# A decoder layer on one core: constants, feed-forward weight rounding and self-attention issue orders moved

## The edit

The masks and identities are made by GpSimd inside the self-attention block, and TensorE waits for them (`made`) only ahead of the first score. The ones in `kst` and `v`, formerly GpSimd's, are written by VectorE. `W_in` is loaded behind the second batch's input and rounded by VectorE after its first projection step; `W_out` and the biases are loaded at the end of self-attention and rounded by VectorE at the start of cross-attention, ahead of its wait for the constants. The feed-forward preparation keeps the transposes and the global maximum, and ScalarE runs one Gelu there. The four issue orders of self-attention are replaced; in SyncE's step the `xb` load comes ahead of the `xT` load.

```diff
-SELF_PE = """s q0 s s q1 e s e s e k0 e s e s k1 s s e wo e e pv e s s e e pv s e s pv s e e v nm pv"""
-SELF_ACT = """q0 e e e q1 e e k0 p2q k1 e e e e p2k e e e ln e e nm"""
-SELF_DVE = """s tb s q0 s norm s s q1 s s t2 s s k0 y k1 s s ta s s s xo v"""
-SELF_POOL = """resid m m m m m p3q m m m p3k m m neg"""
+SELF_PE = """s s q0 s q1 e e s s e k0 e s e s k1 s e s wo e e s s e e pv e s pv s e s pv e e v nm pv"""
+SELF_ACT = """q0 e e q1 e k0 e e p2q e k1 e e e p2k e e ln e e e nm"""
+SELF_DVE = """s s tb s q0 norm s s q1 s s t2 k0 s s k1 y s s s s s ta xo v"""
+SELF_POOL = """resid m m m p3q m m m m m p3k m neg m"""
...
@@ self-attention, SyncE
             def step(ahead, new, front, attend, end):
+                if attend is not None:
+                    t = attend
+                    lone_wait(sp, ready, n_const, (y_ready, t.count(1, -2)))
+                    sp.dma_start(xb[t.slot][:], x_in[t.n].rearrange("(t p) e -> p t e", p=P)).then_inc(xb_loaded[t.slot], 16)
                 if ahead is not None:
...
                     sp.dma_start(xT[a.slot][:], xT_in[a.n].rearrange("k p c -> p k c")).then_inc(xT_loaded[a.slot], 16)
-                if attend is not None:
...
+                    if whole_batch(a) == 1:
+                        ffn.load_w1(sp, ffn_in[0])
...
             run_thirds(sp, nb, step, -3)
+            ffn.load_w2(sp, ffn_in[1], ffn_in[2], ffn_in[3])
...
@@ GpSimd
-            for i in range(3):
-                nc.gpsimd.memset(kst[i][srows:P, :, :], 1.0).then_inc(ones_set, 1)
-                pool.wait_ge(ones_set, 2 * i + 1)
-                nc.gpsimd.memset(v[i][:, :, :, dh:dh + 1], 1.0).then_inc(ones_set, 1)
-                pool.wait_ge(ones_set, 2 * i + 2)
+            n_made = make_masks(nc, pool, made, ident_f, ident_b, mask0, mask1, mask2, sq)
...
@@ TensorE
             pe.wait_ge(ready, n_const)
-            pe.wait_ge(ones_set, 6)
-            pe.wait_ge(banks_set, 2)
...
                 if u == 0:
+                    if whole_batch(b) == 0:
+                        pe.wait_ge(made, N_MADE)
...
@@ VectorE
-            dve.wait_ge(ready, n_const)
-            dve.wait_ge(ones_set, 6)
             for i in range(2):
                 nc.vector.memset(o_bank[i][:], 0.0).then_inc(banks_set, 1)
+            for i in range(3):
+                nc.vector.memset(kst[i][srows:P, :, :], 1.0).then_inc(ones_set, 1)
+                nc.vector.memset(v[i][:, :, :, dh:dh + 1], 1.0).then_inc(ones_set, 1)
+            dve.wait_ge(ones_set, 6)
+            dve.wait_ge(ready, n_const)
...
+                if new is not None and whole_batch(new) == 0:
+                    ffn.round_w1(dve)
...
@@ cross-attention, VectorE
+            for i in range(2):
+                nc.vector.memset(o_bank[i][:], 0.0).then_inc(banks_set, 1)
+            ffn.round_w2(dve)
             dve.wait_ge(ready, n_const)
             dve.wait_ge(ones_set, 6)
-            for i in range(2):
-                nc.vector.memset(o_bank[i][:], 0.0).then_inc(banks_set, 1)
...
+    def round_w2(self, dve):
+        nc, fj, done, w = self.nc, self.fj, self.w2_step, self.w2
+        dve.wait_ge(self.w2_loaded, 48)
+        self.scales(dve, w, done)
+        nc.vector.reciprocal(self.step2[:], self.sc[:]).then_inc(done, 1)
+        for j in range(fj):
+            nc.vector.tensor_scalar(w[:, j, :], w[:, j, :], self.sc[:, j:j + 1], ROUND, ALU.mult, ALU.add).then_inc(done, 1)
+        for j in range(fj):
+            dve.wait_ge(done, 6 + j)
+            nc.vector.tensor_scalar(w[:, j, :], w[:, j, :], ROUND, 127.0, ALU.subtract, ALU.min).then_inc(done, 1)
+        for j in range(fj):
+            dve.wait_ge(done, 6 + fj + j)
+            nc.vector.tensor_scalar(w[:, j, :], w[:, j, :], -128.0, self.step2[:, j:j + 1], ALU.max, ALU.mult).then_inc(done, 1)
...
@@ feed-forward preparation, VectorE and ScalarE
+                dve.wait_ge(ffn.w2_step, 5 + 3 * fj)
+                then(nc.vector.tensor_reduce(amax[:, 0:1], peak[:], AX.X, ALU.max))
+                for k in range(dk):
+                    dve.wait_ge(turned, k + 1)
+                    then(nc.vector.tensor_copy(w1i[:, k, :], banks[k][:].bitcast(BF16)[:, 0:dff]))
+                dve.wait_ge(spread, 1)
...
+                act.wait_ge(ffn.w2_loaded, 48)
+                nc.scalar.activation(warm[:], b1[:], ACT.Gelu).then_inc(warmed, 1)
```

More of the change, by code:

```diff
@@ L73, in count, with whole_batch @@
         return self.n * per_batch + k
+def whole_batch(b):
+    return b.n if isinstance(b.turn, int) else None
 def run_thirds(engine, n_batches, step, first=-2):
@@ L92, in run_thirds @@
         whole(s)
+N_MADE = 17
 E_ORDER = (0, 1, 8, 2, 9, 3, 4, 10, 5, 11, 6, 7, 12, 13)
@@ L122, in unit, with self_attention @@
     return 1, 3 * (u - 8), min(3, 16 - 3 * (u - 8)), 164
-def self_attention(nc, nb, d, heads, xT_in, x_in, weights, x_out, ident_f, ident_b, mask0, mask1, mask2):
+def self_attention(nc, nb, d, heads, xT_in, x_in, weights, x_out, ident_f, ident_b, mask0, mask1, mask2, made, ffn, ffn_in):
     wqk, wv, wo, bqk, bv, bo = weights
@@ L242, in step @@
                     sp.dma_start(xT[a.slot][:], xT_in[a.n].rearrange("k p c -> p k c")).then_inc(xT_loaded[a.slot], 16)
[L243 to L245 removed]
+                    if whole_batch(a) == 1:
+                        ffn.load_w1(sp, ffn_in[0])
                 if new is not None:
                     b = new
[L248 to L254 removed]
+                    lone_wait(sp, ready, n_const, (p1_ready, b.count(4, 2)), (st_done, b.count(units, -2 * units)))
+                    stack(b, 0, 0)
+                    lone_wait(sp, ready, n_const, (p2_ready, b.count(2, 1)))
+                    stack(b, 0, 1)
+                    lone_wait(sp, ready, n_const, (p3_ready, b.count(2, 1)))
+                    stack(b, 0, 2)
+                    lone_wait(sp, ready, n_const, (p1_ready, b.count(4, 4)))
+                    stack(b, 1, 0)
+                    lone_wait(sp, ready, n_const, (p2_ready, b.count(2, 2)))
+                    stack(b, 1, 1)
+                    lone_wait(sp, ready, n_const, (p3_ready, b.count(2, 2)))
+                    stack(b, 1, 2)
                 if end is not None:
@@ L366, in scores_exp @@
                 if e == 0:
+                    if whole_batch(b) == 0:
+                        pe.wait_ge(ones_set, 6)
+                        pe.wait_ge(banks_set, 2)
                     pe.wait_ge(nm_loaded[b.slot], (b.turn + 1) * 16)
@@ L587, in run_stages, with cross_attention @@
         whole(s)
-def cross_attention(nc, nb, skv, d, heads, x_in, cT_in, weights, x_out, xT_out, ident_f, ident_b, peak):
+def cross_attention(nc, nb, skv, d, heads, x_in, cT_in, weights, x_out, xT_out, ident_f, ident_b, peak, ffn):
     wq, wk, wv, wo, bqk, bv, bo = weights
@@ L1048, in _, with make_masks, then @@
             run_stages(dve, nb, step)
+def make_masks(nc, pool, made, ident_f, ident_b, mask0, mask1, mask2, s):
+    half, n_global = 32, 4
+    n = [0]
+    def then(ins):
+        n[0] += 1
+        ins.then_inc(made, 1)
+        pool.wait_ge(made, n[0])
+    for m in (ident_b, ident_f):
+        then(nc.gpsimd.memset(m[:], 0.0))
+        then(nc.gpsimd.affine_select(out=m[:], in_=m[:], compare_op=ALU.not_equal, fill=1.0, base=0,
+                                     pattern=[[-1, P]], channel_multiplier=1))
+    for m, heads_in, cols, apart in ((mask0, 2, s, 4), (mask1, 3, 164, -32), (mask2, 3, 164, -4)):
+        then(nc.gpsimd.memset(m[:], 0.0))
+        then(nc.gpsimd.affine_select(out=m[:], in_=m[:], compare_op=ALU.is_ge, fill=MASKED, base=half - apart,
+                                     pattern=[[0, heads_in], [-1, cols]], channel_multiplier=1))
+        then(nc.gpsimd.affine_select(out=m[:], in_=m[:], compare_op=ALU.is_ge, fill=MASKED, base=half + apart,
+                                     pattern=[[0, heads_in], [1, cols]], channel_multiplier=-1))
+        first = 0 if m is mask2 else cols - n_global
+        then(nc.gpsimd.memset(m[:, :, first:first + n_global], 0.0))
+    then(nc.gpsimd.memset(mask0[0:n_global, :, :], 0.0))
+    return n[0]
@@ new lines, with __init__, load_w1, load_w2 @@
+class Rounding:
+    def __init__(self, nc, sb, sb_short, sem, dff, d, nchunk):
+        self.nc, self.fj = nc, dff // P
+        fj, dk = self.fj, d // P
+        self.w1i = sb("w1i", [P, dk, dff], BF16)
+        self.w2 = sb("w2q", [P, fj, d])
+        self.b1 = sb("b1", [P, fj])
+        self.b2 = sb("b2", [P, d])
+        self.step1 = sb("step1", [P, fj])
+        self.step2 = sb("step2", [P, fj])
+        self.gain = sb("gain", [P, fj])
+        self.amax = sb("amax", [P, 4])
+        self.hmax = sb("hmax", [P, nchunk, fj // 2])
+        self.gather = sb("gather", [P, 4])
+        self.warm = sb("warm", [P, fj])
+        self.w1 = sb_short("w1", [P, fj, d])
+        self.w1b = sb_short("w1b", [P, fj, d], BF16)
+        self.a1 = sb_short("a1", [P, fj])
+        self.sc = sb_short("sc", [P, fj])
+        self.w1_loaded = sem("w1_loaded")
```

(132 more changed lines are left out.)

23 lines of the change are left out of this document (10 added, 13 removed).

## What the kernel has to compute

```python
def mask(i, j):                      # self-attention
    return (abs(i - j) <= 32) | (i < 4) | (j < 4)

def quantize_w8_per(w, axis):
    amax = jnp.clip(jnp.max(jnp.abs(w), axis=axis, keepdims=True), 1e-08, None)
    scale = 127.0 / amax
    return jnp.clip(jnp.round(w * scale), -128.0, 127.0) / scale

def ffn(x, W_in, b_in, W_out, b_out):
    hidden = gelu(quantize_a16(x) @ quantize_w8_per(W_in, 0) + b_in)
    return quantize_a16(hidden) @ quantize_w8_per(W_out, 1) + b_out

x = layernorm(x + self_attention(x))
x = layernorm(x + cross_attention(x, ctx))
x = layernorm(x + ffn(x))
```

## The kernel as it stood

| what | value |
|---|---|
| time, median of three | 3126.82 us |
| profiled execution: time, span | 3132.34 us, 3130.6 us |
| PE busy | 2787.5 us, 89% |
| DVE busy | 2478.2 us, 79% |
| ACT busy | 1720.1 us, 55% |
| POOL busy | 1335.0 us, 43% |
| self-attention steady stretch, 120 to 1350 us | 1230 us, of which PE busy 1159.31, DVE 980.36, POOL 769.71, ACT 620.69; granted clock 1.00, DMA share 0.69 |

### One profiled run, no edit

One profiled execution on the slowest core, in us unless ns is written; L12 is line 12 of the kernel. 1 busy time (PEld: TensorE's weight loads), 2 busy tenths in 40 slices (PEclk: granted clock), 3 DMA queues, 4 the chain that ended last, 5 costly groups with the idle time before them and its releaser, 6 DMA issues. The chain is left out here.

```text
span 3130.6 us, 77290 instructions
## 1 busy us (share of the span) xinstructions
PE 2787.5 (89%) x21650; PEld 1950.6 (62%) x21714; DVE 2478.2 (79%) x5422; ACT 1720.1 (55%) x3331; POOL 1335.0 (43%) x2306
## 2 busy tenths in 40 slices
PE   4999999999999999995788888888884899899998
PEld 3666666666666666663566666665662344788887
DVE  2787787877877778784799999999996788577776
ACT  2454454544545445452577767777762688444444
POOL 4666665666656666563222223222220444112111
PEclk8999999999999999997899999999996899999999
DMA  5666767767667676662777778778772687555554
GB/s 85 112 112 111 112 111 112 111 111 112 111 110 111 111 111 109 113 107 60 131 154 151 153 153 153 151 154 155 151 145 64 238 305 295 195 188 181 201 185 144
DMA packets 377425, 444.53 MB, mean 142 GB/s; under 512 B 87440, under 2 KB 303632, under 8 KB 377360
## 3 DMA queue, kind: packets, MB, share of 16 engines
q1 hardware_dynamic: 377360, 443.73, 66.6%
HBM read 146.81 MB, written 117.44 MB: 84 GB/s over the span
## 5 line engine op out<-in xcount | busy, mean ns | idle before, releaser
L458 ACT ACTIVATE probs<-bank 128x512 f32<-128x512 f32 (+2 forms) x896 | 488.6, 569 | 418.1 <-PE bank L376 412.8
L503 DVE TENSOR_REDUCE negmax<-bank 128x2 f32<-128x512 f32 (+2 forms) x896 | 553.5, 645 | 154.4 <-PE bank L354 152.2
L1430 PE MATMUL bank_f<-w2q,hq 128*128 128x256 f32 x2048 | 443.7, 380 | 6.9 <-ACT hq L1445 6.9
L1430 PEld LDWEIGHTS bank_f<-w2q,hq 128*128 128x128 f32 x2048 | 390.1, 191 | 60.4 <-ACT hq L1445 7.2
L354 PE MATMUL bank<-kst,qst 96*128 96x256 bf16 (+1 forms) x2048 | 333.1, 253 | 58.0 <-DMA kst<-part2k 52.6
L302 POOL TENSOR_SCALAR_AFFINE_SELECT probs<-probs 124x438 f32<-124x438 f32 (+1 forms) x640 | 347.6, 543 | 78.5
L350 PE MATMUL bank<-mask,ident_b 128*128 128x512 bf16 (+2 forms) x832 | 307.1, 369 | 34.5 <-DVE negmax L503 16.5
L376 PE MATMUL bank<-qst,kst 99*128 99x256 bf16 (+1 forms) x2048 | 317.2, 254 | 3.6 <-DMA qst<-nmT 2.6
L986 DVE TENSOR_REDUCE negmax<-bank 128x4 f32<-128x480 f32 x512 | 311.8, 650 | 9.8 <-PE bank L802 8.8
L932 ACT ACTIVATE probs<-bank 120x512 f32<-120x512 f32 x512 | 284.1, 593 | 50.6 <-PE bank L813 47.0
L335 PE MATMUL bank<-xT,w_qk 128*128 128x260 f32 x1024 | 272.3, 389 | 23.3 <-DVE bank L479 23.1
(11 more groups left out here) (170 smaller groups left out, 5233.1 us busy)
## 6 DMA issues: line engine op xcount, KB each, us to landing
hidden_scratch<-hid SPq DMA_DIRECT2D x96, 512.0 KB, 2.7
back<-hidden_scratch SPq DMA_DIRECT2D x96, 512.0 KB, 5.2
x_scratch<-xo SPq DMA_DIRECT2D x128, 256.0 KB, 2.2
qst<-part0q SPq DMA_DIRECT2D x192, 130.0 KB, 3.9
kst<-part0k SPq DMA_DIRECT2D x192, 130.0 KB, 4.4
qst<-part0q SPq DMA_DIRECT2D x192, 128.0 KB, 3.8
xT<-in_xT SPq DMA_DIRECT2D x64, 260.0 KB, 2.8
qst<-part1q SPq DMA_DIRECT2D x128, 130.0 KB, 4.4
```

Source lines behind the costliest of these rows:

```text
L458: nc.scalar.activation(probs[u][:], e_bank[i % 2][:, 0:nh * cols], ACT.Exp, scale=float(dh) ** -0.5).then_inc(probs_ready, 1)
L503: nc.vector.tensor_reduce(negmax[:, t, h0:h0 + nh], s_bank[i % 2][:, 0:nh * cols].rearrange("p (h k) -> p h k", k=cols), AX.X, ALU.max, ne ...
L1430: last = nc.tensor.matmul(banks[2 + c.parity][:, t * d:(t + 1) * d], hq[j % 2][:, i, t * P:(t + 1) * P], w2q[:, 2 * j + i, :], start=(j + ...
```

## A guess before measuring

The self-attention loop was taken as bound by TensorE, busy 1159 of 1230 us. From 3126.82 us, fixed parts summing to 38 us and 22 us in the loop came off, giving 3067 us, range 3035 to 3096.

## Measured

The edit saved 2.5% of the run time.

The changed kernel takes 3048.15 us (3044.46 to 3050.72, three runs) against 3126.82 us. The ratio is 0.9746, 95% interval 0.9724 to 0.9768, 78.7 us less.

What follows compares the result with a forecast made beforehand.

Steps and rivals of the forecast that it cites:

- The start: Before the first projection: masks made beside the loads bring it from 23.06 to near 11.5 us, removing about 11 us.
- the rounding of W_in: At the start: its load and rounding land in idle time while batch 0 is stacked and cost nothing.
- The feed-forward preparation: Block before the first feed-forward input load: some 6 of 37.6 us stay, removing about 31 us.
- The rounding of W_out: Moved to the start of cross-attention: VectorE free near 1480 us, against first projection read at 1476.67; 4 us given back.
- The loop: Self-attention steady loop: VectorE's earlier second k rest shortens the last-k wait, 0.35 us a batch, 22 us over 61 batches.
- The counter-case: Self-attention loop: new orders misplace VectorE and ScalarE work, 0.75 us a step, 46 us, giving 3135 us; slower given 0.04.

## Looking back

### Why the prediction was right in sign and size, and where its steps missed

The forecast was 3067 us with a range from 3035 to 3096; measured were 3048.15 us, and the direction and the range held. It forecast a gain of 60 us and 78.7 us came. The main cause of the measured outcome is two terms of about the same size: the self-attention step became 0.66 us shorter (21.80 to 21.15 us, 41 us over 63 steps), because TensorE no longer waits for the last part of k at its head (44.6 us between 300 and 1300 us, then none; all its waits there fell from 57.6 to 24.7 us); and the feed-forward preparation shrank from 37.6 to 4.5 us (33 us). The start gave 10 us more, and the passage to cross-attention took back 2 us.

That the number held so well is in part luck. In the loop the forecast missed two effects of opposite sign: the new issue orders gain 60 us by themselves, not 22, and a collision of VectorE and GpSimd, told below, takes about 19 us of it back. With that collision removed in either of two ways the kernel takes 3031.34 or 3024.17 us, below the range.

**The start, forecast at 11 us.** 10.0 us came, by the mark that ends the first batch's maxima. The first projection was forecast at 11.5 us and ran at 12.29 us, held by the load of its own input; before, the loads' own time could not be seen, as the ones written by GpSimd ended later. That the rounding of W_in would be hidden was right: VectorE did it from 22.04 to 30.2 us, and TensorE waited for the last k stack until 32.31 us, 7.8 us from its issue against 8.5 us before.

**The feed-forward preparation, forecast at 31 us.** 33.0 us came, from the global maximum to the first input load. What stays was put at 6 us and measured 4.5 us: TensorE's 16 transposes (1.87 us) and the copies start with the block, and only the chain of the maximum comes behind them.

**The rounding of W_out, forecast to give back 4 us.** It gave back 0.8 us, and 1.1 us more went at the end of self-attention, where SyncE now issues three loads. The load was forecast to land 2 us into the cross-attention block; VectorE began to round 1.1 us into it, behind a clearing of banks, without a wait on it, and the rounding took 10.4 us where 11 were assumed. So it ended 11.5 us into the block, against the 10.7 us at which VectorE used to get its first work. By its own figures the forecast came to less than 4 us too: a load landing near 1468 us and 11 us of rounding end at 1479 us, 2 to 3 us behind the 1476.67 us at which VectorE had read its first projection.

**The loop, forecast at 0.35 us a batch, 22 us.** This is the step that failed, in its size and in the part of the change that it credited. 0.66 us and 41 us came. The wait that it named, for the last part of k, was the right one, and it went altogether. For the cause the forecast named one word, VectorE's second k rest ahead of the layernorm sums, which would bring the last k part forward. With that word alone put back the kernel lost only 0.14 us a step (0.9763 of before for 0.9746): the rest moved by 3.05 us, and ScalarE, which reads it after three more exponentials, moved by 0.55 us; the last k part was issued 0.08 us later and the wait stayed away. What the four orders do as a whole is larger than the forecast and larger than the result: put alone into the kernel before they took the step from 21.80 to 20.85 us, 60 us in all (ratio 0.9812, with every other stage as before).

**What gave part of it back, and was not in the forecast at all.** The change also loads the residual's input ahead of the next batch's input. With the new orders, that puts GpSimd's sum of residual and bias (1.27 us) on top of VectorE's normalization of the heads' output, and the pair of instructions took 1.87 us for 0.76 in one step and 0.85 us for 0.42 each on average. What VectorE does behind it in the step came later, the row maxima too: TensorE waited 16.1 us in a thousand for them, and not at all with the loads put back. With only the loads put back in their old order the kernel took 3031.34 us (0.9674 of before), and with the load kept early but the sum moved behind GpSimd's first mask 3024.17 us (0.9656). So the change as made leaves 17 us (the step, 0.27 us by 63) to 28 us (0.9746 less 0.9656 of 3126.82) on the table. The kernel before already showed where to look: the mean of that instruction was 700 ns and its least 418.

The Trainium skill, in "SBUF — State Buffer", section "Who interferes with whom", says that a VectorE instruction with two SBUF inputs contends with a GpSimd instruction that reads SBUF, that this is an exclusive lock, and that the order of issue decides who waits. The traces agree, both ways. Where GpSimd's sum started first, the normalization took up to 1540 ns for 418, 1.1 us more, most of the 1.27 us that the sum lasts. Where the normalization started first, it kept its 418 to 426 ns, and the sum took up to 1546 ns.

**How the wait went.** The runs show two ways. First, the places: the old orders let GpSimd make the third q part only after five masks, 12.02 us into the step, and SyncE's fixed order holds every k stack behind it. With GpSimd's sum moved behind its first mask in the old orders, all of it slipped, the wait rose from 44.6 to 69.6 us a thousand and the kernel took 3158.08 us. With everything changed but the orders (in the loop, the two loads swapped) the third q part moved up by 0.64 us and the wait fell to 32.5 us. Second, the spacing, which is the larger share in the changed kernel: against the end of the step the last k stack is issued only 0.2 us sooner than before (4.11 and 3.94 us ahead of it), but it lands in 4.3 us where it took 5.4 us, as the first k stacks are issued earlier and lie further ahead of it. With the third q part put back behind five masks in the changed kernel, the last k stack was issued at 17.10 us instead of 17.04 us but took 5.2 us instead of 4.3 us to land, and 13.7 us of wait came back; the step grew by 0.13 us, 8 us of time, which is near what two executions of one kernel can differ by.

What stays open is how the 0.95 us of the orders divides among their words. The two words put back are worth 0.13 and 0.14 us in the changed kernel, and neither was tried by itself in the old orders; the rest lies in TensorE's and ScalarE's orders and in the other moved words, which were not tried one by one. Part of it is the collision, which the old orders have (a mean of 700 ns) and the new orders alone do not (422 ns); its price in the old orders was not measured by itself.

The counter-case, a step longer by 0.75 us and 3135 us, did not come about with the new orders. That a word in a worse place can lengthen the step is shown in the old orders, where GpSimd's sum behind its first mask made it 0.45 us longer.

### What to carry to other kernels

In a pipeline with fixed orders per engine, look for the in-order queue that the awaited tile comes through, and ask what the first item held in it waits for: a late q part held all of k here. Before a load is moved up, look at which work it starts sooner and on what it then falls; an instruction whose longest time is several times its least is where to look. Measure the halves of a change apart: here one was worth 59 us, the other 63, and both together 79. A forecast that holds by its total can still have a large gain and a loss in it that it didn't see.

### What the runs showed that was not expected

- The part of the change outside the orders, in the loop the swap of two loads, shortened the step by 0.37 us with the old orders; with the new ones the swap lengthened it by 0.27 us.
- A transfer of 130 KB issued at the same place in the step landed in 4.3 or in 5.2 us (medians), by how closely the stacks ahead of it were issued.
- When GpSimd's sum and VectorE's normalization met, only the one that started second became longer: 418 to 1540 ns for the normalization, 1.27 to 1.55 us for the sum.
- In the old orders, the word that ended the collision made the kernel 29 us slower, since it also delayed the stacks.
